# Spline picks of the last router in sets of 4, 4, 4, 3 and 1 groups, with three shifted slots

## The diff under test

In the queries the second router's sets become 4, 4, 4, 3 and 1 groups. The third set's pick takes two instructions a slot and its later steps come 40 slots sooner (`soon`); the last two groups are scored sooner after their start, and their sets are picked at three instructions a slot (`late`). The closings stand 40 slots apart up to the last group's start and 11 apart after it, instead of 6 for the last set. The multiplication by gamma moves from slot 10 of a closing to slot 20, behind the attention's affine step, and for the closings after the last group's start it goes from GpSimd to VectorE together with the last addition. The turned one-hots get 6 buffers for 4, the magnitudes 2 for 1. The queries' tokens are turned in slots 2 to 4 instead of 6 to 8, and the keys' maximum over all tokens is taken one slot later. The rest of the edits replaces the fixed four groups by the size of a set.

```diff
-    def __init__(self, groups, lead, first, first_lead, last_lead, **slots):
-        self.groups, self.lead, self.first, self.first_lead, self.last_lead, self.slots = groups, lead, first, first_lead, last_lead, slots
-        self.quads = groups // QUAD
+
+
+    def __init__(self, sizes, lead, first, first_lead, last_lead, slots, late=None, soon=None):
+        self.sizes, self.lead, self.first, self.first_lead, self.last_lead, self.slots = sizes, lead, first, first_lead, last_lead, slots
+        self.groups, self.sets = sum(sizes), len(sizes)
+        self.begin = [sum(sizes[:q]) for q in range(self.sets)]
+        self.calm = self.start(self.groups - 1) if late else None
+        self.late, self.soon = late or {}, soon or {}
+        self.ends = []
+        for i in range(self.groups):
+            q, k = self.place(i)
+            own = self.set_start(q) + self.slot(q, "end")
+            if i:
+                after = self.ends[-1] + lead
+                if late and after > self.calm:
+                    after = self.ends[-1] + last_lead
+                own = after if k else max(own, after)
+            self.ends.append(own)
     def start(self, i):
-        quick = QUAD - 1
+        quick = self.sizes[0] - 1
         return self.first + self.first_lead * min(i, quick) + self.lead * max(i - quick, 0)
-    def quad(self, q):
-        return self.start(QUAD * q + QUAD - 1)
+    def place(self, i):
+        q = max(q for q in range(self.sets) if self.begin[q] <= i)
+        return q, i - self.begin[q]
+
+    def members(self, q):
+        return range(self.begin[q], self.begin[q] + self.sizes[q])
+
+    def set_start(self, q):
+        return self.start(self.begin[q] + self.sizes[q] - 1)
+
+    def of_group(self, i, name):
+        return self.late.get(name, self.slots[name]) if self.late and self.start(i) + self.lead >= self.calm else self.slots[name]
+
+    def slot(self, q, name):
+
+        if q == self.sets - 3 and name in self.soon:
+            return self.soon[name]
+        return self.of_group(self.begin[q] + self.sizes[q] - 1, name)
     def end(self, i):
-        q, k = divmod(i, QUAD)
-        return self.quad(q) + self.slots["end"] + k * (self.lead if q < self.quads - 1 else self.last_lead)
+        return self.ends[i]
+
+    def alone(self, i):
+
+        return self.late and self.ends[i] >= self.calm
     def steps(self):
         return self.end(self.groups - 1) + self.slots["last"] + 1
    ...
-    ohT = mem.ring("fohT", QUAD, [NTILES, GROUP], F32R)
+    ohT = mem.ring("fohT", at["turned"], [NTILES, GROUP], F32R)
     yb, xe = mem.ring("fy", 2, [P, GROUP]), mem.sb("fxe", [P, GROUP])
-    score = mem.ring("fe", slots.slots["scores"], [P, QTILES, SCORES])
+    score = mem.ring("fe", at["scores"], [P, QTILES, SCORES])
...
-    best, mag = mem.sb("fbest", [P, QTILES]), mem.sb("fmag", [P, QTILES])
+    best, mags = mem.sb("fbest", [P, QTILES]), mem.ring("fmag", 2, [P, QTILES])
...
-        e = score[q % len(score)]
-        order = K["order"][:, 0:8].unsqueeze(1).to_broadcast([P, QTILES, 8])
+        e, size, n = score[q % len(score)], slots.sizes[q], TILES * slots.sizes[q]
+        order = K["order"][:, 0:8].unsqueeze(1).to_broadcast([P, n, 8])
...
+            v.wait_ge(S.ohT, slots.begin[q])
+        for k in range(size):
...
-        if q:
-            v.wait_ge(S.scaled, QUAD * q)
-        m = st.at(v.tensor_reduce(mag[:, :], hb[:, :, :], AX, ALU.add))
+        if q >= 2:
+            v.wait_ge(S.scaled, slots.begin[q - 1])
+        m = st.at(v.tensor_reduce(mag[:, 0:n], hb[:, 0:n, :], AX, ALU.add))
...
+        for q, s in sets_at(step):
+            pick, o, spline_at, end = [slots.slot(q, n) for n in ("pick", "o", "spline", "end")]
+            if s == pick:
+                strands["pick", q] = picked(v, q)
+            if pick <= s < o:
+                take(strands["pick", q], slots.slot(q, "rate"))
+            if s == o - 1:
+                finish(strands["pick", q])
+            if s == spline_at:
+                strands["spline", q] = splined(v, q)
+            if spline_at <= s < end:
+                take(strands["spline", q], slots.slot(q, "rate"))
+            if s == end - 1:
+                finish(strands["spline", q])
         for i, s in ends_at(step):
...
+            y = group(yb[i % 2][:, :])
+            if s == at["gain"] and slots.alone(i):
+                v.wait_ge(S.yn, i + 1)
+                v.tensor_tensor(y, y, V["gamma"][:, :].unsqueeze(1).to_broadcast([P, TILES, C]), ALU.mult).then_inc(S.gain, 1)
+            if s == at["last"] and slots.alone(i):
+                v.wait_ge(S.gain, i + 1)
+                v.wait_ge(S.shift, i + 1)
+                v.tensor_tensor(xg(i), xg(i), y, ALU.add).then_inc(S.done, 1)
...
-            if s == at["gain"]:
+            if s == at["gain"] and not slots.alone(i):
                 p.wait_ge(S.yn, i + 1)
                 p.tensor_tensor(y, y, V["gamma"][:, :].unsqueeze(1).to_broadcast([P, TILES, C]), ALU.mult).then_inc(S.gain, 1)
-            if s == at["last"]:
+            if s == at["last"] and not slots.alone(i):
                 p.wait_ge(S.gain, i + 1)
                 p.wait_ge(S.shift, i + 1)
                 p.tensor_tensor(xg(i), xg(i), y, ALU.add).then_inc(S.done, 1)
...
-    slots = SplineSlots(groups, lead, 0, 4, lead, scores=2, stats=9, root=11, nmr=13, norm=22, x=23, xh=25, h=26, act=28, c=29, s=30, tanh=30,
+    slots = SplineSlots([4] * (groups // 4), lead, 0, 4, lead, dict(scores=2, turned=4, stats=9, root=11, nmr=13, norm=22, x=23, xh=25, h=26, act=28, c=29, s=30, tanh=30,
                         arg=31, ex=32, pick=33, rate=2, o=78, spline=88, end=99,
-                        again=-9, y=5, shift=6, stats2=7, root2=9, nmr2=11, norm2=15, gain=21, last=22)
-    begin = slots.start(QUAD - 1) + 8 * lead
+                        again=-9, y=5, shift=6, stats2=7, root2=9, nmr2=11, norm2=15, gain=21, last=22))
+    begin = slots.set_start(0) + 8 * lead
     steps = begin + lead * (groups - 1) + length
     at = lambda step: ((i, s - ahead) for i, s in live(step - begin + ahead, 0, groups, length + ahead, lead))
...
-                if s == 27:
+                if s == 28:
                     v.wait_ge(bT, i + 1)
                     v.tensor_reduce(tp[0:1, TILES + 1:TILES + 2], misc[0:1, 0:P], AX, ALU.max).then_inc(one, 1)
-                if s == 29:
+                if s == 30:
                     v.wait_ge(wide1, i + 1)
                     v.tensor_scalar(T["nmax"][:, i:i + 1], misc[:, P:P + 1], -1.0, None, ALU.mult).then_inc(nmax, 1)
...
-                if s == 26:
+                if s == 27:
...
-                if s == 28:
+                if s == 29:
...
-    slots = SplineSlots(groups, QLEAD, QSLOTS + AHEAD - 2, QLEAD, 6, scores=1, c=73, stats=13, root=15, nmr=18, norm=20, x=30, xh=31, h=70, act=71, s=73, tanh=73, arg=74, ex=76,
-                        pick=77, rate=1, o=153, spline=163, end=191,
-                        again=0, y=3, shift=4, stats2=5, root2=6, nmr2=7, norm2=8, gain=10, last=11)
+    slots = SplineSlots([4] * (groups // 4 - 1) + [3, 1], QLEAD, QSLOTS + AHEAD - 2, QLEAD, 11, dict(scores=1, turned=6, c=73, stats=13, root=15, nmr=18, norm=20, x=30, xh=31, h=70, act=71, s=73, tanh=73, arg=75, ex=77,
+                        pick=78, rate=1, o=153, spline=163, end=191,
+                        again=0, y=3, shift=4, stats2=5, root2=6, nmr2=7, norm2=8, gain=20, last=21),
+                        late=dict(h=32, act=33, c=34, s=35, tanh=35, arg=36, ex=37, pick=38, rate=3, o=68, spline=76, end=80),
+                        soon=dict(rate=2, o=113, spline=123, end=151))
     steps = slots.steps()
...
-    miscn, misc_uses = bank_uses(groups, [("x", 6, 0), ("b", 30, 0), ("d", 55, 0), ("r", 59, 0), ("y", 79, 0), ("o", 90, 0), ("f", 109, 0)])
+    miscn, misc_uses = bank_uses(groups, [("x", 2, 0), ("b", 30, 0), ("d", 55, 0), ("r", 59, 0), ("y", 79, 0), ("o", 90, 0), ("f", 109, 0)])
...
-                if s == 8:
+                if s == 4:
                     v.wait_ge(xh, i + 1)
                     v.tensor_tensor(pair[i % 2][1][:, :], misc[:, :], pair[i % 2][0][:, :].bitcast(F32), ALU.subtract).then_inc(xl, 1)
...
-                if s == 7:
+                if s == 3:
                     a.wait_ge(xT, i + 1)
...
-                if s == 6:
+                if s == 2:
                     pe.wait_ge(norm0, i + 1)
                     misc_free(pe, "x", i)
                     turn(pe, misc, group(xn[i % 3][:, :]), ident).then_inc(xT, 1)
```

More of the change, by code:

```diff
@@ L1199, in uses @@
     def uses(self):
-        s = self.slots
         for i in range(self.groups):
[L1203 to L1206, removed]
+            yield self.start(i) + self.of_group(i, "x"), "fx", i
+            yield self.start(i) + self.of_group(i, "h"), "fh", i
+            yield self.start(i) + self.of_group(i, "c"), "fc", i
+            yield self.start(i) + self.of_group(i, "s"), "fs", i
             yield self.end(i) + 0.2, "fd", i
```

(69 more changed lines are left out.)

32 lines of the change are left out of this document (15 added, 17 removed).

## The computation

```python
x = x + 0.5 * _L1_ffn_ref(_layernorm(x), ...)
x = x + _L1_attn_ref(_layernorm(x), ...)
x = x + 0.5 * _L1_ffn_ref(_layernorm(x), ...)

def _L1_ffn_ref(x, ...):
    cluster_gates = _calibrate(xf @ cluster_sigs.T, knot_values, temperature)
    cluster_idx = jnp.argmax(cluster_gates, axis=-1)
    tile_gates = _calibrate(xf @ sigs.T, knot_values, temperature)
    sel_gates = jnp.take_along_axis(tile_gates.reshape(-1, 8, 8), cluster_idx[:, None, None], axis=1)[:, 0, :]
    tile_idx = cluster_idx * TPC + jnp.argmax(sel_gates, axis=-1)
    h = jax.nn.gelu(xf @ compress_w1 + compress_b1, approximate=False)
    comp = jnp.tanh(h @ compress_w2 + compress_b2)
    hh = jax.nn.relu(jnp.einsum('ni,nig->ng', comp, spline_w1[tile_idx]) + spline_b1[tile_idx])
    mag = jnp.einsum('ng,ngo->no', hh, spline_w2[tile_idx]) + spline_b2[tile_idx]
    y = xf + mag * directions[tile_idx] * output_scale[0]
    return layernorm(y) * norm_gamma + norm_beta
```

## The kernel as it stood

| | before |
|---|---|
| median of 3 runs | 3421.3 us (3406.5 to 3435.9) |
| the profiled execution | 3410.4 us, its span 3408.6 us |
| PE, DVE, ACT, POOL busy | 88%, 73%, 52%, 27% of the span |
| granted TensorE clock, mean | 0.912 |

### One profiled run, no edit

How to read it: one execution, slowest core, us unless ns; L and a number is a source line. 1 busy time by engine, 2 the same in 40 slices (tenths; PEclk the granted TensorE clock), 3 DMA queues, 4 the chain that set the end, 5 groups by cost and what they waited for, 6 DMA issues and landing times. The chain is left out here.

```text
span 3408.6 us, 46590 instructions
## 1 busy us (share of the span) xinstructions
PE 2984.3 (88%) x16194; PEld 1795.0 (53%) x16194; DVE 2489.6 (73%) x5969; ACT 1758.4 (52%) x2677; POOL 925.7 (27%) x901
## 2 busy tenths in 40 slices
PE   7999959999999997999986678999799998989852
PEld 5666623444344433666654455656566555555532
DVE  6878768888888871778774897777466687787745
ACT  3344406777777766444434555455345555545543
POOL 2111021211111200111110454565223322434234
PEclk9999968999999988999995789899899999999955
DMA  2000022122122111000000000000000000000000
GB/s 75 1 1 1 1 93 95 62 85 92 61 85 92 62 39 54 1 1 1 1 1 1 1 13 13 19 19 25 32 13 7 13 13 7 13 7 26 7 10 22
DMA packets 33697, 99.02 MB, mean 29 GB/s; under 512 B 4184, under 2 KB 4792, under 8 KB 29240
## 3 DMA queue, kind: packets, MB, share of 16 engines
q1 hardware_dynamic: 31288, 91.85, 7.4%
q10 hardware_dynamic: 2176, 4.19, 0.3%
HBM read 53.56 MB, written 42.47 MB: 28 GB/s over the span
## 5 line engine op out<-in xcount | busy, mean ns | idle before, releaser
L698 DVE TENSOR_REDUCE att_mx<-att_pair 128x2 f32<-128x1024 f32 x512 | 617.4, 1221 | 132.1 <-PE att_pair L947 131.7
L873 ACT ACTIVATE att_pt<-att_pair 128x1024 f32<-128x1024 f32 x512 | 522.7, 1026 | 223.5 <-PE att_pair L957 220.9
L969 PE MATMUL att_o<-att_pt,att_vx 128*32 128x256 f32 x4096 | 331.3, 409 | 10.6 <-ACT att_oT L879 5.8
L947 PE MATMUL att_pair<-att_k,att_q 24*128 24x512 f32 x1024 | 273.9, 538 | 48.0 <-DMA att_k<-att_spread_k 13.9
L957 PE MATMUL att_pair<-att_q,att_k 26*128 26x512 f32 x1024 | 261.9, 512 | 0.1
L957 PEld LDWEIGHTS att_pair<-att_q,att_k 26*128 26x128 f32 x1024 | 97.4, 188 | 191.6 <-issue 163.7
L449 ACT ACTIVATE ffnA_h<-ffnA_up,b 128x512 f32<-128x512 f32 x144 | 99.2, 689 | 189.2 <-PE ffnA_up L105 185.7
L449 ACT ACTIVATE ffnB_h<-ffnB_up,b 128x512 f32<-128x512 f32 x144 | 99.1, 689 | 189.0 <-PE ffnB_up L105 183.3
L1847 ACT ACTIVATE att1k_sq<-att1k_k 128x512 f32<-128x512 f32 x128 | 76.4, 597 | 190.4 <-PE att1k_k L105 187.8
L947 PEld LDWEIGHTS att_pair<-att_k,att_q 24*128 24x128 f32 x1024 | 100.9, 196 | 134.1 <-ACT att_pt L873 87.2
L969 PEld LDWEIGHTS att_o<-att_pt,att_vx 128*32 128x32 f32 x4096 | 91.3, 111 | 141.8 <-issue 120.6
(11 more groups left out here) (541 smaller groups left out, 7972.7 us busy)
## 6 DMA issues: line engine op xcount, KB each, us to landing
att_q<-att_spread_q SPq DMA_DIRECT2D x16, 1024.0 KB, 5.0
att_k<-att_spread_k SPq DMA_DIRECT2D x16, 1024.0 KB, 4.8
att_spread_q<-att_qhi SPq DMA_DIRECT2D x32, 256.0 KB, 2.5
att_spread_k<-att_khi SPq DMA_DIRECT2D x32, 256.0 KB, 3.4
context<-att1k_ctx SPq DMA_DIRECT2D x16, 512.0 KB, 2.6
att1q_cin<-context SPq DMA_DIRECT2D x16, 512.0 KB, 3.2
X<-L_attn_x ACTq DMA_DIRECT2D x8, 512.0 KB, 6.8
att_spread_q<-att_qlo SPq DMA_DIRECT2D x16, 256.0 KB, 2.5
```

Of the source, the lines that this page charges most:

```text
L698: v.tensor_reduce(top[b % 2][:, t, h:h + 2], pair("s", k)[:, :].rearrange("p (h n) -> p h n", h=2), AX, ALU.max, negate=True).then_inc(mx, 1)
L873: a.activation(pt[k % 8][:, :, :].rearrange("p h n -> p (h n)"), pair("t", k)[:, :], ACT.Exp, scale=scale).then_inc(p_, 1)
L947: last = pe.matmul(pair("s", k)[:, (j - j0) * 512:(j - j0 + 1) * 512], qb[b % 3][r, u, t * P:(t + 1) * P], kb[b % 3][r, u, :], start=True, ...
L969: last = pe.matmul(obank[j * BLOCK:(j + 1) * BLOCK, cols], vxb[b % 3][:, t, 4 * u + j, :], pt[(2 * g + j // 2) % 8][:, j % 2, cols], start ...
```

## Measured

New time over old: 0.9892, so faster.

| | before | after |
|---|---|---|
| median, 12 runs each | 3420.4 us (3406.5 to 3435.9) | 3378.5 us (3373.0 to 3406.1) |
| ratio after to before, 95% interval | | 0.9892 (0.9867 to 0.9916) |
| the profiled execution, its span | 3410.4, 3408.6 us | 3383.3, 3381.5 us |
| PE, DVE, ACT, POOL busy | 88%, 73%, 52%, 27% | 88%, 74%, 52%, 27% |
| granted TensorE clock, mean | 0.912 | 0.908 |

The kernel is 1.1% faster: 42 us, by the interval 29 to 45 us. In one pair of profiles the whole spans are of little use for finding where it came from: the first instruction of the keys that splits turned tokens starts at 1906.9 us before and at 1924.3 us after, although nothing ahead of it was changed. So the last two stages are cut at marks of their own.

A forecast was written before the change was run, and what follows sets the result against it. No engine was taken as the limit by itself; program order, set by the slots, bounds the kernel, mostly at its end. Terms: 34 - 8 + 6 + 11 = 43 us less, so 3378 us, range 3350 to 3412.

The forecast's parts named there:

- a tail term: End of the program, with hardly any attention left: 129 us before, 95 us after the new sets, 34 us given back.
- gains beside attention: Gamma moved behind attention's reciprocal root, 6 us, and TensorE's waits in queries and keys, 11 us.
- the 13 us for the turning of three groups: In the new tail: three turnings of picked one-hots instead of four, three quarters of 19.6 us.
- the compression product at 3279.8 us: Old tail: taken as the last tokens reaching the spline's compression product, start of the 129 us to the end at 3408.6.
- 35 in the forecast: New tail: a pick of three groups with three closings between its steps, 35 us.
- what the forecast had put beside the pick: New tail: three closings between the steps of the pick of three groups, within its 35 us.
- forecast as 47: New tail's end: 30 us for three closings beside the one-group pick, 17 us for the last closing and store.
- The moved work: The third set's work moves from the tail into attention and costs about 8 us there.
- Gamma: GpSimd's 1.28 us scaling ahead of attention's reciprocal root, moved behind it: 0.8 us for each of eight groups, 6 us won.
- The turning and the keys: TensorE's waits in queries (20.0 us) and keys (22.5 us): a third of each won, 14 us at most, 11 counted.
- The other side: Third set's pick makes VectorE 20 us late, closings keep the tail's old length: 3440 us; slower by over 1%: chance 0.04.

## Looking back

### Why the prediction held, and where its steps were wrong

The forecast was 43 us less, 3378 us; the kernel took 3378.5 us, 42 us less (29 to 45). The total was right and its shares were not: a tail term about twice too large was made up by gains beside attention that were priced at half or less. That the sum met the measured time to a microsecond is luck.

**What made it faster.** The main cause is that TensorE waits less in the part of attention beside which the second router picks and closes, and that its clock no longer falls behind these waits. From the first group's bias rows to the last's (a mark that each group passes once) it took 726.5 us instead of 751.6, and the time at 1.2 GHz in it fell from 23.9 to 3.4 us, half of which, some 10 us, is an estimate of the clock's share. Turning the tokens four slots sooner alone won 17.7 us there, moving gamma behind the affine step alone 13.3 us, both with the new sets 25.1. The tail after the last group's exit shrank by 17.7 us (125.0 to 107.3) through the new sets, and the last group paid 10.6 us for the work that was moved beside it (96.1 to 106.7). The sum is 32 us.

**The tail: a term too large.** The forecast counted 129 us for the old end and 95 for the new, 34 us won. The new sets alone brought the stretch after the last exit from 125.0 to 107.0 us, 18 us. The step that failed is the 13 us for the turning of three groups between their pick and their closings. The forecast also misread the old end: the compression product at 3279.8 us, taken for the last tokens', is that of the third group from the end; the last group's statistics began at 3300.0 us and its product at 3320.3. The sum has a pick, turnings and closings, and nothing for the last group's own normalising and scoring. In the new kernel the pick of three took about what was said, from the last exit at 3275.4 us to the first of the products at its end, which form the one-hots, at 3305.5 (30 us, against 35 in the forecast). From there to the first closing of those three, at 3341.3 us, it took 36 us where 13 were counted. In between stood what the forecast had put beside the pick: only two of the four closings of the third set ran there, the other two came after it (3311.9 and 3329.3 us), and with them the last group's own normalising and scoring, whose statistics began at 3297.1 us, 21.6 us after its tokens were there, because they stand behind closings and pick in VectorE's order. The rest, 40 us from there to the end, was forecast as 47. With the last group's statistics, normalising and scoring moved ahead (slots 1 to 11 after its start for 13 to 35) the last pick ended 13 us sooner in the tail, but the end came only 7.2 us sooner, since the closings follow each other 8.4 us apart.

**The moved work: right in kind and near in size.** 8 us were forecast for the third set's work beside attention; with the new sets alone the last group took 7.6 us longer from its bias rows to its exit, in the whole change 10.6.

**Gamma: half its size.** The forecast was 0.8 us for each of eight groups, 6 us, as the part of gamma's 1.28 us on GpSimd that holds up the attention's reciprocal root. Moving gamma alone won 13.3 us, 3.2 to 3.3 in each of four intervals. The forecast had left out VectorE and the clock. Beside gamma and the last addition on GpSimd, VectorE took 1.10 us for the root's input instead of 0.17, and 2.06 us for the normalising behind the root instead of 1.12; TensorE's turning behind them waited 2.14 us instead of 0.57; and in the same four intervals TensorE then ran at 1.2 GHz for 3.4 us, which it didn't with gamma moved.

**The turning and the keys: one too small, one not clear.** Of TensorE's two waits, 20.0 us for the turned tokens' low half and 22.5 us for the keys' maximum, a third each was taken, and 11 us counted. Turning the tokens sooner alone won 17.7 us: the six waits of 20.0 us shrank to 8.1, and the time at 1.2 GHz fell by 10.2 us, a term that the forecast did not have. The keys' later maximum alone was no faster (ratio 1.0013, 0.9976 to 1.0050), and undone in the changed kernel it left 3381.8 us: no gain of it in the whole time is shown. TensorE's wait for the maximum shrank all the same, from 24.2 to 10.6 us with that slot alone; in the three profiles with the later slot the sixteen groups of the keys took 391 to 394 us and in the five with the old one 401 to 407, if half of the time at 1.2 GHz is taken as lost, which is an estimate.

**The other side.** The forecast's way to a slower kernel was 20 us lost by VectorE falling behind under the third set's doubled pick rate. The new sets alone took 751.5 us between the bias rows where the kernel before took 751.6, but the last five of the fifteen intervals in it took 3.3 us more; it may be part of the last group's 7.6 us too. So there was such a loss, of a few microseconds and not 20.

What stays open: the 32 us of the queries lie within the interval of the measured 42 (29 to 45). The keys' later maximum could hold the other 10 us, about 12 by the estimate above, but no run shows it in the whole time.

### What to carry to other kernels

An engine that takes its program in order passes a wait on to whatever stands behind it, as TensorE did with VectorE's late low half. Price a moved instruction by what it does to the others: on GpSimd, by how much VectorE's instructions beside it grow, and in front of TensorE, by the wait and by the time at the lower clock behind it. Here these two made 13.3 us of an instruction of 1.28 us. When a tail is split into smaller sets, list everything that is still in line after the split (older closings, the last group's front) in each engine's order, since that, and not the shorter chain, sets the new end.

### What the runs showed of the hardware

While GpSimd adds or multiplies two tensors, some VectorE instructions wait it out. In the tail after the change (timeline: start us, length us, then what ran) the step of the pick that takes 0.32 us took 1.33 us beside GpSimd's addition, and the one that takes 0.27 took 1.22:

```profile
3282.80 0.32 DVE L1296 SCALAR_TENSOR_TENSOR att1q_fpiece<-att1q_fpast,vslope,vknots 128x96 f32<-128x96 f32 x1
3283.15 0.27 DVE L1301 COPY_PREDICATED att1q_fgate<-att1q_fpast,att1q_fpiece 128x96 f32<-128x96 uint32 x1
...
3283.66 1.26 POOL L1433 TENSOR_TENSOR att1q_fy<-att1q_fy,att1q_fxe 128x512 f32<-128x512 f32 x1 [4.51 <-ACT att1q_fy L1508]
3283.70 1.33 DVE L1296 SCALAR_TENSOR_TENSOR att1q_fpiece<-att1q_fpast,vslope,vknots 128x96 f32<-128x96 f32 x1
...
3284.88 1.28 POOL L1435 TENSOR_TENSOR X<-X,vbeta 128x512 f32<-128x512 f32 x1
3285.07 1.22 DVE L1301 COPY_PREDICATED att1q_fgate<-att1q_fpast,att1q_fpiece 128x96 f32<-128x96 uint32 x1
```

The longer ones end when GpSimd's addition ends or just after (3285.0 and 3286.3 us against 3284.9 and 3286.2). The Trainium skill, GPSIMD Engine Reference, section Key points, says that GpSimd shares its SBUF interfaces with VectorE and that VectorE instructions with two SBUF inputs or in a two-port mode contend with it; these rows agree, with about 1 us for each such meeting. Not all are held: four statistics of 128x128 took 0.87 us beside a GpSimd addition (from 2916.84 us in the kernel before) and 0.87 us without one (from 2922.44).

Between the first and the last bias rows of the kernel before, TensorE's clock fell six times from 2.4 to 1.2 GHz, for 3.4 us five times and once for 6.8. Each time that was at or just behind a wait of TensorE of 2.1 to 4.2 us, before the turning of a group's `y`; at two such waits of 2.9 and 3.0 us it did not fall. After the change these waits were at most 1.5 us, and the clock did not fall at any of them.

The other surprise is how far the stages ahead of the change vary: the first high half in the keys began anywhere between 1906.7 and 1943.4 us in eight profiles, while the stretch between the bias rows in the kernels that have both the turning and gamma moved was 724.6 to 726.5 us. It goes with the granted clock: ahead of that high half it was 0.92 in the profile with 1906.7 us and 0.89 in that with 1943.4, and the whole kernel before took 3390.3 us in a run at a mean of 0.918 and 3439.5 us in one at 0.900.
